# Token rows and records as three products of rounded parts, and finer waits around the routed tiles, in a two-layer language-model tower

### Which function is being tuned?

```
h = gelu(codebook[x] @ W1 + b1) @ W2 + b2          # 32 x 128 tokens, D = 256, hidden 1024; codebook of 2048 rows
h = h + attn0(layernorm(h))                        # layernorm again with gain g, 16 heads of 16, causal, q/k/v from one 256 x 768 weight
h = h + moe(layernorm(h))                          # 8 routed experts (top 2) and 2 shared ones, inner 256, silu(x w1) * (x w3) @ w2
h = h + attn1(layernorm(h))                        # low-rank additions to the weights, k and v rounded to a fixed grid
h = h + bitlinear_ffn(layernorm(h))                # inner 1024, ternary weights, activations rounded to 8 bits
```

### Which lines change?

The second token weight, the hidden tiles, the record weight and the transposed rows are each kept as hi and lo, and `row_tile` and `rows_qkv` add three products of rounded operands where one full-precision product stood. ScalarE writes the hi parts, VectorE the lo parts and both parts of the weights; `row_tile` waits for all eight lo parts of its group, `rows_qkv` for the lo part of its rows and once for the split of the record weight. The new buffers lie where the token rows (`resid`) and the raw expert weights come later. At the routed tiles the row buffer `ex` lies elsewhere, so that its loads no longer wait for the last addition of the shared experts; TensorE waits there for the last `hid`, and for the additions only before its first down product; ScalarE waits for the last down product of the shared experts. Ahead of layer 1's attention TensorE does 45 transposes of the identity into a PSUM bank that nobody reads, waits for the first gathered rows and does 30 more. VectorE finishes the norm of a row before it adds the next row's routed part in the first two steps there. Two pairs of semaphores become one each.

```diff
--- before.py
+++ after.py
@@ -78,6 +78,12 @@
+        with ExitStack() as early_:
+            sb("codebook_place", [P, KD, ROWS], at=early_)
+            wqkv_hi = sb("wqkv_hi", [P, KD, 3 * D], F32R, at=early_)
+            wqkv_lo = sb("wqkv_lo", [P, KD, 3 * D], F32R, at=early_)
+            txT_hi = sb("txT_hi", [P, 2, KD, P], F32R, at=early_)
+            txT_lo = sb("txT_lo", [P, 2, KD, P], F32R, at=early_)
         resid = sb("resid", [P, SEQ, D])
@@ -108,6 +114,11 @@
         gate = sb("gate", [P, TOP, SEQ])
+        with ExitStack() as early_:
+            tw2_hi = sb("tw2_hi", [P, KH, D], F32R, at=early_)
+            tw2_lo = sb("tw2_lo", [P, KH, D], F32R, at=early_)
+            thid_hi = sb("thid_hi", [P, KH, 512], F32R, at=early_)
+            thid_lo = sb("thid_lo", [P, KH, 512], F32R, at=early_)
         with ExitStack() as raw_:
@@ -137,7 +148,6 @@
             txn = sb("txn", [P, 4, D], at=t_)
-            txT = sb("txT", [P, 2, KD, P], at=t_)
             trec = sb("trec", [P, 3, REC], at=t_)
@@ -185,6 +195,7 @@
                     sw2_lo = sb("sw2_lo", [P, NS, KI, D], F32R, at=s_)
+                    ex = sb("ex", [P, 2, D], at=s_)
@@ -224,7 +235,6 @@
                 w13_hi = sb("w13_hi", [P, E, KD, 2 * INTER], F32R, at=e_)
-                ex = sb("ex", [P, 2, D], at=e_)
                 exT_hi = sb("exT_hi", [P, 2, KD, P], F32R, at=e_)
@@ -269,9 +279,9 @@
         wst_quantized = sem("wst_quantized")
-        t_hid_psum, t_hid, t_row_psum, t_row = (sem(n) for n in ("t_hid_psum", "t_hid", "t_row_psum", "t_row"))
-        t_chain, t_rstd, t_norm, t_xT_psum, t_xT, t_qk_psum, t_v_psum, t_rec = (
-            sem(f"table_{n}") for n in ("chain", "rstd", "norm", "xT_psum", "xT", "qk_psum", "v_psum", "rec"))
+        t_hid_psum, t_hid, t_hid_low, t_row_psum, t_row = (sem(n) for n in ("t_hid_psum", "t_hid", "t_hid_low", "t_row_psum", "t_row"))
+        t_chain, t_rstd, t_norm, t_xT_psum, t_xT_hi, t_xT, t_qk_psum, t_v_psum, t_rec = (
+            sem(f"table_{n}") for n in ("chain", "rstd", "norm", "xT_psum", "xT_hi", "xT", "qk_psum", "v_psum", "rec"))
         r_store = [sem(f"record_stored{b}") for b in range(3)]
@@ -291,8 +301,8 @@
         y_gathered = [sem(f"y_gathered{b}") for b in range(2)]
-        y_added, y_added_all = sem("y_added_first"), sem("y_added_both")
-        F = {n: sem(f"f_{n}") for n in ("moments var rstd xn chain scales q q_psum xT gate_psum up_psum silu prod pchain pinv"
+        y_added = sem("y_added")
+        F = {n: sem(f"f_{n}") for n in ("moments var xn chain scales q q_psum xT gate_psum up_psum silu prod pchain pinv"
                                         " pq back pq_psum pT down_psum resid").split()}
@@ -398,7 +408,6 @@
             sp.wait_ge(scattered, 16 * TOP * SEQ)
-            sp.wait_ge(S["resid"], G * NS * GS)
@@ -508,7 +517,7 @@
                     if has(s):
-                        seen(pool, y_added_all, s - 2)
+                        seen(pool, y_added, s - 2, 2, 2)
                         for c in range(TOP):
@@ -579,9 +588,9 @@
                     pool.tensor_scalar(fminus[:, b, :], fmv[:, b, :, 0], -1.0, 0.0, ALU.mult, ALU.add).then_inc(F["var"], 1)
-                    seen_pair("var", q)
-                    pool.tensor_tensor(frstd[:, b, :], fvar[:, b, :], minus_half[:, 0:2], ALU.pow).then_inc(F["rstd"], 1)
-                    seen_pair("rstd", q)
+                    seen(pool, F["var"], q, 1, 2, PAIRS)
+                    pool.tensor_tensor(frstd[:, b, :], fvar[:, b, :], minus_half[:, 0:2], ALU.pow).then_inc(F["var"], 1)
+                    seen(pool, F["var"], q, 2, 2, PAIRS)
                     seen(pool, F["chain"], q - 2, 3, 3, PAIRS)
@@ -639,11 +648,13 @@
                     if n >= 2:
-                        pe.wait_ge(t_hid, n - 1)
+                        pe.wait_ge(t_hid, 2 * n - 3)
                     if t == 1 and m == 6:
...
                         pe.wait_ge(tok_rest, 16)
+                    if n == KH:
+                        pe.wait_ge(tok_shared_in, TOK_LOADS)
                     for k in range(KD):
@@ -654,14 +665,16 @@
                 for k in range(KH):
-                    mm = pe.matmul(PS[:, 2 + n % 2, 0:D], thid[:, k, r * P:(r + 1) * P], tw2[:, k, :],
-                                   start=(k == 0), stop=(k == KH - 1))
+                    hi, lo = thid_hi[:, k, r * P:(r + 1) * P], thid_lo[:, k, r * P:(r + 1) * P]
+                    pe.matmul(PS[:, 2 + n % 2, 0:D], hi, tw2_hi[:, k, :], start=(k == 0), stop=False)
+                    pe.matmul(PS[:, 2 + n % 2, 0:D], hi, tw2_lo[:, k, :], start=False, stop=False)
+                    mm = pe.matmul(PS[:, 2 + n % 2, 0:D], lo, tw2_hi[:, k, :], start=False, stop=(k == KH - 1))
                 mm.then_inc(t_row_psum, 1)
...
                 if n:
-                    pe.wait_ge(t_xT, n)
+                    pe.wait_ge(t_xT, n + 1)
                 for k in range(KD):
@@ -671,23 +684,28 @@
             def rows_qkv(n):
-                pe.wait_ge(t_xT, n + 1)
+                pe.wait_ge(t_xT, n + 2)
                 qk, v = record_banks(n)
...
                 for k in range(KD):
-                    mm = pe.matmul(PS[:, qk], txT[:, n % 2, k, :], wqkv[0][:, k, 0:2 * D], start=(k == 0), stop=(k == KD - 1))
+                    hi, lo = txT_hi[:, n % 2, k, :], txT_lo[:, n % 2, k, :]
+                    pe.matmul(PS[:, qk], hi, wqkv_hi[:, k, 0:2 * D], start=(k == 0), stop=False)
+                    pe.matmul(PS[:, qk], hi, wqkv_lo[:, k, 0:2 * D], start=False, stop=False)
+                    mm = pe.matmul(PS[:, qk], lo, wqkv_hi[:, k, 0:2 * D], start=False, stop=(k == KD - 1))
                 mm.then_inc(t_qk_psum, 1)
...
                 for k in range(KD):
-                    mm = pe.matmul(PS[:, v, 0:D], txT[:, n % 2, k, :], wqkv[0][:, k, 2 * D:], start=(k == 0), stop=(k == KD - 1))
+                    hi, lo = txT_hi[:, n % 2, k, :], txT_lo[:, n % 2, k, :]
+                    pe.matmul(PS[:, v, 0:D], hi, wqkv_hi[:, k, 2 * D:], start=(k == 0), stop=False)
+                    pe.matmul(PS[:, v, 0:D], hi, wqkv_lo[:, k, 2 * D:], start=False, stop=False)
+                    mm = pe.matmul(PS[:, v, 0:D], lo, wqkv_hi[:, k, 2 * D:], start=False, stop=(k == KD - 1))
                 mm.then_inc(t_v_psum, 1)
             hidden(0)
-            pe.wait_ge(t_hid, KH)
-            pe.wait_ge(tok_shared_in, TOK_LOADS)
+            pe.wait_ge(t_hid_low, KH)
             for n in range(4):
@@ -700,7 +718,7 @@
                     rows_qkv(n)
-                pe.wait_ge(t_hid, (t + 1) * KH)
+                pe.wait_ge(t_hid_low, (t + 1) * KH)
                 for n in range(4 * t, min(4 * t + 4, RT - 1)):
@@ -756,6 +774,9 @@
                     pe.wait_ge(T["y"], NT)
+                    keep_busy(45)
+                    pe.wait_ge(y_gathered[0], 2 * 16)
+                    keep_busy(30)
@@ -903,6 +924,11 @@
+            def keep_busy(n):
+
+                for i in range(n):
+                    pe.transpose(PS[:, 3, 0:P], ident[:], ident[:])
+
             def xn_turn(g):
@@ -973,7 +999,7 @@
-            pe.wait_ge(S["resid"], G * NS * GS)
+            pe.wait_ge(S["hid"], G * NS * KI)
@@ -1009,6 +1035,8 @@
                         pe.wait_ge(w_lo, 2 * NS + 2 * j + 2)
+                    if j == 0:
+                        pe.wait_ge(S["resid"], G * NS * GS)
                     seen(pe, T["hT"], j, 1, 1, NT)
@@ -1108,7 +1136,7 @@
                     act.wait_ge(t_v_psum, n - 1)
-                nc.scalar.copy(txT[:, n % 2].rearrange("p k n -> p (k n)"), PS[:, 6, 0:D]).then_inc(t_xT, 1)
+                nc.scalar.copy(txT_hi[:, n % 2].rearrange("p k n -> p (k n)"), PS[:, 6, 0:D]).then_inc(t_xT_hi, 1)
@@ -1134,6 +1162,8 @@
                     nc.scalar.activation(thid[:, m, :], PS[:, n % 2], ACT.Gelu_apprx_tanh, bias=tb1[:, m:m + 1]).then_inc(t_hid, 1)
+                    act.wait_ge(t_hid, 2 * n + 1)
+                    nc.scalar.copy(thid_hi[:, m, :], thid[:, m, :]).then_inc(t_hid, 1)
                 if t:
@@ -1320,7 +1350,7 @@
-            act.wait_ge(S["resid"], G * NS * GS)
+            act.wait_ge(S["down_psum"], G * NS * 2)
             skewed(act, tile_step, NT, 3, 2)
@@ -1399,10 +1429,25 @@
+            def hidden_low(t, lo, hi):
+
+                for m in range(lo, hi):
+                    dve.wait_ge(t_hid, 2 * (t * KH + m) + 2)
+                    dve.tensor_tensor(thid_lo[:, m, :], thid[:, m, :], thid_hi[:, m, :].bitcast(F32), ALU.subtract).then_inc(t_hid_low, 1)
+
+            def row_low(n):
+
+                dve.wait_ge(t_xT_hi, n + 1)
+                dve.tensor_tensor(txT_lo[:, n % 2].rearrange("p k n -> p (k n)"), PS[:, 6, 0:D],
+                                  txT_hi[:, n % 2].rearrange("p k n -> p (k n)").bitcast(F32), ALU.subtract).then_inc(t_xT, 1)
+
             def table_rows(t):
...
                 for n in range(4 * t, 4 * t + 4):
+                    if n == RT - 1:
+                        row_low(RT - 4)
```

(35 more changed lines are left out.)

### What did one profiled run look like?

One profiled execution on the slowest core, in us unless ns is written; L12 is line 12 of the kernel. 1 busy time (PEld: TensorE's weight loads), 2 busy tenths in 40 slices (PEclk: granted clock), 3 DMA queues, 4 the chain that ended last, 5 costly groups with the idle time before them and its releaser, 6 DMA issues.

```text
span 1272.8 us, 26955 instructions
## 1 busy us (share of the span) xinstructions
PE 1158.5 (91%) x10082; PEld 906.3 (71%) x10098; DVE 874.3 (69%) x1603; ACT 693.1 (54%) x1322; POOL 451.9 (36%) x587
## 2 busy tenths in 40 slices
PE   7999967999999988999899999489999999978887
PEld 4566545777777467888688888368888888745665
DVE  1441116899999484546466666479999999869997
ACT  2122317888888322324554554157767777656664
POOL 0100012333331117754400000456556564157664
PEclk9899987999999998999999999689999999999999
DMA  7333134545671013220233333211110110000011
GB/s 260 116 116 112 71 115 154 171 134 163 190 233 40 2 50 137 104 75 1 67 100 100 105 104 100 71 30 32 30 35 26 36 31 14 2 5 30 30 34 38
DMA packets 64333, 103.92 MB, mean 82 GB/s; under 512 B 9104, under 2 KB 47680, under 8 KB 63696
## 3 DMA queue, kind: packets, MB, share of 16 engines
q1 hardware_dynamic: 50800, 58.14, 13.9%
q0 software_dynamic: 13408, 44.05, 10.9%
HBM read 60.22 MB, written 41.94 MB: 80 GB/s over the span
## 4 chain that ended last, share of the span: by engine, by line
PE 68%; POOL 7%; issue 7%; ACT 7%; DVE 6%; DMA 4%; SPq 2%; POOLq 0%; ACTq 0%; DVEq 0%
PE banks L825 7%; PE banks L833 5%; PE banks L783 4%; PE banks L854 4%; PE banks L867 4%; PE banks L657 4%; PE banks L648 3%; POOL fpq L604 3%; PE banks L842 2%; PE banks L680 2%; DMA ex<-placed_x 2%; PE banks L1002 2%; PE banks L1004 2%; PE banks L1003 2%; PE banks L934 2%
## 5 line engine op out<-in xcount | busy, mean ns | idle before, releaser
L1516 DVE TENSOR_REDUCE rmax<-banks 128x16 f32<-128x2048 f32 x64 | 146.7, 2292 | 57.4 <-PE banks L783 57.3
L825 PE MATMUL banks<-ident,prob 128*128 128x128 f32 x1024 | 138.8, 279 | 15.4 <-ACT prob L1159 11.8
L1159 ACT COPY prob<-banks 128x512 f32<-128x512 f32 x256 | 137.8, 592 | 18.8 <-PE banks L825 18.3
L1523 DVE TENSOR_TENSOR prob<-banks,rmax 128x2048 f32<-128x2048 f32 x64 | 146.5, 2288 | 1.1
L513 POOL DMA_INDIRECT yrow<-placed_y,place x64 | 63.4, 991 | 199.8 <-DMA placed_y<-ey 184.0
L1186 ACT ACTIVATE prob<-prob 128x2048 f32<-128x2048 f32 x64 | 122.7, 1916 | 19.0 <-DVE prob L1523 19.0
L825 PEld LDWEIGHTS banks<-ident,prob 128*128 128x128 f32 x1024 | 111.8, 141 | 29.3 <-ACT prob L1159 18.9
L560 POOL DMA_INDIRECT placed_x<-mxn,place x64 | 63.9, 999 | 46.2 <-DVE tile_expert L1698 27.0
L466 POOL DMA_INDIRECT record<-qkv_table,idx x32 | 30.5, 952 | 139.3 <-PE banks L854 125.4
L498 POOL TENSOR_SCALAR k_pair<-kv,minus_z,half_s 128x256 f32<-128x256 f32 x64 | 38.6, 608 | 111.4 <-DVE kv L1542 111.4
L1275 ACT ACTIVATE hid<-banks 128x512 f32<-128x512 f32 x32 | 19.1, 598 | 98.8 <-PE banks L934 87.9
(11 more groups left out here) (232 smaller groups left out, 3054.9 us busy)
## 6 DMA issues: line engine op xcount, KB each, us to landing
placed_x<-zeros SPq DMA_DIRECT2D x8, 1152.0 KB, 7.4
ex<-placed_x SPq DMA_DIRECT2D x72, 128.0 KB, 2.2
placed_y<-ey SPq DMA_DIRECT2D x72, 128.0 KB, 1.7
qkv_table<-trec SPq DMA_DIRECT2D x16, 512.0 KB, 2.6
w_sb<-in_w SPq DMA_DIRECT2D x10, 512.0 KB, 5.2
wst<-in_w_gu POOLq DMA_DIRECT2D x4, 1024.0 KB, 6.2
out<-resid SPq DMA_DIRECT2D x32, 128.0 KB, 1.7
w_sb<-in_w SPq DMA_DIRECT2D x10, 256.0 KB, 4.2
```

Source lines behind the costliest of these rows:

```text
L825: mm = pe.transpose(PS[:, 4 + r % 2, c * P:(c + 1) * P], prob[:, b, 4 * r + c, :], ident[:])
L1159: nc.scalar.copy(prob[:, b, 4 * r:4 * r + 4, :].rearrange("p a n -> p (a n)"), PS[:, 4 + r % 2, :]).then_inc(a["pT"], 1)
L1516: dve.tensor_reduce(rmax[:], sc, AX.X, ALU.max).then_inc(a["rmax"], 1)
L1523: dve.tensor_tensor(prob[:, b], sc, spread(rmax[:], P), ALU.subtract).then_inc(a["shifted"], 1)
```

### How fast was the old version?

| | us |
|---|---|
| median of 3 | 1275.09 (1274.99 to 1276.54) |
| the profiled execution | 1274.82 |
| its span | 1272.8 |
| TensorE (PE) busy | 1158.5 (91%) |
| VectorE (DVE) busy | 874.3 (69%) |
| ScalarE (ACT) busy | 693.1 (54%) |
| GpSimd (POOL) busy | 451.9 (36%) |

### What was predicted before the run?

TensorE was taken to set the setup's pace, with VectorE beside it. The setup loses 24.5 and gains 21 (+3), routed tiles -4.5, unread transposes -5.5: sum -7, so 1268 us, range 1258 to 1279.

### Faster or slower?

Change in run time: +0.55%.

| | before | after |
|---|---|---|
| median of 6, us | 1274.62 (1269.07 to 1276.54) | 1281.41 (1278.93 to 1281.91) |
| span of the profiled execution | 1272.8 | 1279.6 |
| PE busy | 1158.5 | 1153.8 |
| DVE busy | 874.3 | 907.1 |
| ACT busy | 693.1 | 713.8 |

The ratio after to before is 1.0055, 95% interval 1.0041 to 1.0069: the change made the kernel about 7 us slower. TensorE has less work than before, and waits more.

What follows compares the result with a forecast made beforehand.

Steps and rivals of the forecast that it cites:

- late start: Setup: first row tiles wait for VectorE's splits and begin near 40 us instead of 24.5, +15.5 us.
- the gain of the three products: Setup: rounded products replace full-precision ones, 13 us saved over 128 row-tile products and 8 us in records, -21 us.
- the last group: End of the setup: a loss of 0.5 us.
- lower clock after waits: Setup: TensorE leaves a 16 us idle stretch at its lower clock, +2.5 us.
- wait for the weight sums: Setup: the split of the record weight delays the weight sums that TensorE waits for, +3 us.
- three turns from hidden to records: Setup: each of three turns gets a rounding and a subtraction longer, +3 us together.
- The routed tiles: Routed tiles start without the 2.98 us wait for their first rows, and warm, -4.5 us.
- The unread transposes: Before layer 1's attention: they keep the clock up into its first records, -5.5 us.
- The named way to the other side: Setup: VectorE's late start pushes weight sums and ternary rounding before row tiles, 12 us more, 1280 us; slower 0.20.

Runs made afterwards that it cites:

- the setup's part alone: The changed kernel with row buffer and waits, norm order and missing transposes put back as before, so only the setup's three products remain: 1287.1 us.
- only the parts outside the setup: The kernel before plus the routed tiles' row buffer and waits, joined semaphores, the transposes and the norm order: 1268.63 us, ratio 0.9958.

### Why was the prediction wrong?

**The main cause of the loss.** The kernel became 7 us slower (1281.41 against 1274.62 us), because the first row tiles wait 17.54 us for VectorE. VectorE's program stood still for 28.68 us on the last constant, then did a sum and 8.4 us of splits before TensorE could go on. With the splits put ahead of that wait, and nothing else changed, the kernel took 1266.62 us. The late start costs about 15 us and turns a gain into a loss. It does not explain why the forecast of 7 us faster missed, because the forecast had it.

**The late start was foreseen, and priced nearly right.** The prediction put the first row tile near 40 us, 15.5 us late; it began at 40.94, 16.5 us late. The step that failed is the other side of the sum: the gain of the three products, put at 21 us, and the last group, put at a loss of 0.5 us. The setup was to lose 24.5 and gain 21, a net loss of 3 us, and it lost 14.25 us in the trace (12 us by time, when the kernel ran with the setup's part alone). Term by term, in us:

| term of the setup | forecast | in the trace |
|---|---|---|
| gain of the three products | -21 | -14.8 |
| late start of the first row tile | +15.5 | +16.5 |
| lower clock after waits | +2.5 | +3.3 |
| wait for the weight sums | +3 | +1.9 |
| three turns from hidden to records | +3 | +4.2 |
| last group | +0.5 | +3.7 |

The last row is what the last group lacked of the 3.7 us that its products and turn should have saved. The right column adds to 14.8, half a microsecond above the 14.25 measured. Of the 11 us that the setup's forecast was off, 6 are the gain and 3 the last group.

**The gain of the three products was too large: -21 us forecast, about -15 found.** The prediction divided a 7.17 us group of 16 products by 16, 448 ns each; that length runs to the modelled end of the last one, and a product's start to the next start is shorter. For the rounded ones it took the lower end, 0.35 us for three. Start to start, four row tiles took 13.8 us before (74.55 to 88.36 us in the trace), 3.45 each, and 2.88 after (93.46 to 104.97): 0.57 us less, 9.2 us over 16 tiles instead of 13. A record with its transposes went from 2.80 us to 2.45: 5.6 us over 16 instead of 8. Three rounded products of 256 columns are 0.36 us against 0.43, a saving of a sixth and no more. The Trainium skill, in "TensorE: Matmul & The Clock Gate", section "Wait — 56ns, not 53.3ns?", puts the start-to-start time of a product at the higher clock at its columns divided by 2.4 GHz and some 2.5 ns. The Trainium skill, in "FP8 and Floating Point Precision", section "TensorE Precision Notes", puts true float32 at four passes. By an estimate from these two pages four passes of 256 columns take 427 ns, or 437 ns with the 2.5 ns at each, and the trace has 431 ns. By the first page alone one pass is an estimated 109 ns, and the rounded product took 120 ns, so three against four save less here than a quarter.

**The turns cost more.** Each of the three turns from hidden tiles to records, priced at 1 us, took about 1.4 us more (in the third of the four groups of 512 rows 2.91 us from the first transpose to the first record product, 1.54 before). In that turn TensorE waits 2.36 us for a chain of gelu, rounding, copy and subtraction on two engines. The weight sums were priced at 3 us and showed a wait of 1.90 us. The reason given for them held: the split of the record weight takes 2.7 us on VectorE, and the last sum starts 11.94 us after the second group's hidden part instead of 9.27. Behind this wait and the first turn the first record ran at the lower clock: the granted clock was 0.63 from 82 to 84 us and 0.52 from 84 to 86, and the record took 3.68 us from its first product to the next record's transposes, against 2.19 us in the group after. That is 1.5 us more of lower clock than the one stretch that the prediction had.

**The last group gave nothing back; it was missed.** It was priced at 0.5 us of loss beside its share of the gain. From its hidden part to layer 0's first maximum both kernels take 66.9 us, where four row tiles (2.3 us), eight records (2.8 us) and a turn (-1.4 us) should have saved 3.7. In VectorE's order the lo parts of row tiles 13 and 15 stand behind the normalisation of tiles 15 and 16, and TensorE waits for both. Timeline of VectorE and then of PE in the changed kernel:

```profile
179.59 0.41 DVE L1464 TENSOR_SCALAR txn<-trow,tmv,trstd 128x256 f32<-128x256 f32 x1 [0.67 <-POOL trstd L454]
179.92 0.42 DVE L1441 TENSOR_TENSOR txT_lo<-banks,txT_hi 128x256 fp32r<-128x256 f32 x1
...
180.49 0.41 PE L679 MATMUL banks<-ident,txn 128*128 128x128 f32 x2 [2.67 <-DVE txT_lo L1441]
...
190.28 0.41 PE L679 MATMUL banks<-ident,txn 128*128 128x128 f32 x2 [0.57 <-DVE txT_lo L1441]
```

Between these two waits the work ran partly at the lower clock: the granted clock was 0.72 from 181 to 187 us. In the kernel before it was 1.00 over this whole part, and the one wait there was 0.60 us. That these two waits and the clock are the cause is read from the trace and not shown by a run of its own.

**The clock after the long idle time** was foreseen (2.5 us). TensorE's last product before the wait ended at 23.4 us, the granted clock is 0.50 in the stretch from 28 us on, and 0.76 in the stretch from 44 to 46 us. The first 18 products took 0.21 us or more instead of 0.12, about 1.8 us in all. The level of 0.50 is 1.2 GHz.

**The routed tiles came out near their price.** The prediction said -4.5 us, by rows that are no longer waited for and a clock that stays up. They are part of the 6 us that the kernel before gained when it was given only the parts outside the setup (1268.63 us). From layer 0's first maximum to the first transpose of routed rows the time went from 416.35 to 411.2 us, and from there to the last routed product from 194.1 to 192.6, together 6.7 us. But the first of these was still 414.4 us in the kernel with the setup's part alone, which has the old waits, and 411.3 to 411.6 us in three further kernels with the moved waits (only the parts outside the setup, the splits put first, no unread transposes). So 3 of its 5 us are theirs and 2 are not pinned down, which leaves about 4.5.

**The unread transposes were priced too high**, at 5.5 us, of which the two slow groups that the prediction named make 3.4. Without them the kernel took 1283.24 us, 1.8 us more, within overlapping intervals. The mechanism, that they keep the clock up through the first records, failed in the changed kernel: TensorE was idle for 1.1 and 0.5 us behind them, the granted clock was 0.66 from 826 to 828 us and 0.50 from 828 to 830, and the first 16 products took 3.52 us. In the kernel with the splits put first the same transposes were followed by groups of 2.05 us. With the routed tiles the forecast for the parts outside the setup was 10 us of gain, and by themselves they gained 6.

**The named way to the other side** came with the right place and the wrong size: VectorE's late start was to push the weight sums and the ternary rounding ahead of the next row tiles and cost 12 us more, 1280 us in all. The time is 1281.41 us, near that number by luck: the later losses came through the smaller gain, the turns and the last group. The weight sums cost 1.9 us, and the ternary rounding never held TensorE up.

**With the late start gone the setup breaks even.** With the splits put first, layer 0's first maximum came at 195.05 us, against 195.30 before the change: a start of the first row tile that is still 2.4 us late (26.87 against 24.48), the turns, the lower clock and the last group use up what the products save. The 8 us by which that kernel beats the one before (1266.62 against 1274.66 us) are in the main those of the parts outside the setup, which gave 6 us by themselves.

What stays open: why part of the time between the stages differs by about 2 us from kernel to kernel, and what decides whether the clock survives the wait behind the transposes.

### What carries over to other kernels?

When a change gives an idle engine new work, look at where the work stands in that engine's program, not at its busy share: VectorE was busy for only 21.2 of the first 60 us even with the new work, and yet 8.4 us of new work behind an unrelated wait cost 15 us. Moving the block ahead of the wait was worth as much as all that the three products saved, about 15 us each. And take the price of a product from start to start over a long run, since three rounded products replace a float32 one at five sixths of its time.

### What did the runs show of the hardware?

- At the higher clock (granted 1.00) one float32 product of 256 columns followed another after 431 ns, and one rounded product another after 120 ns, so three of them save 0.07 us of 0.43.
- After 17.5 us of idle time TensorE ran at 1.2 GHz (granted 0.50) for 4 us. Behind 75 transposes and two waits of 1.1 and 0.5 us the clock fell in the profiled execution of the changed kernel (3.52 us for 16 products) and not in that of the kernel with only the parts outside the setup (2.05 us).
